# Decay sums read back as broadcast rows from DRAM, paired state buffers, one bias product, and two blocks of products in the other order

## What was changed

- The running sums of all chunks are transposed once, copied to SBUF, stored to DRAM, and read back for each tile, broadcast over all 128 partitions (rows, two buffers). ScalarE reads these rows; dAU, the row products and their waits are gone.
- The states have two sets of buffers; the last state of a tile is written where the next tile starts, with no copy between.
- The gates are written twice, so that the bias product of the middle layer has a contraction of 32 rows with high and low parts of the bias in one matrix: one product for each chunk in place of two.
- In TensorE's order the output products of the scan's second head (SSD 6) stand ahead of the last down-projection products of the middle layer (MOE 4).
- Two buffers of the second phase (h1_hi, h1_lo) now share space with Wd_hi and Wd_lo, and yT with rows.

```diff
@@ order of the work in a round, TensorE
-    ((MOE, 4, 2), (SSD, 6, 1)),
+    ((SSD, 6, 1), (MOE, 4, 2)),
@@ SyncE
+            def load_rows(t):
+                if t >= 2:
+                    sp_.wait_ge(s_exp, 2 * (t - 1))
+                sp_.dma_start(rows[t % NB][:], cs_d[CH * t:CH * (t + 1), :, :].partition_broadcast(P)
+                              ).then_inc(s_rows[t % NB], 16)
             for t in range(NT):
                 tile(t, t % NB)
+                if t == 0:
+                    sp_.wait_ge(s_csT, 1)
+                    sp_.dma_start(cs_d.rearrange("n h q -> (n h) q"), csT[:]).then_inc(s_csd, 16)
+                    sp_.wait_ge(s_csd, 16)
+                    load_rows(0)
+                if t + 1 < NT:
+                    load_rows(t + 1)
@@ router, gates written twice (g16 is now [P, CH, 2, 2 * NE], gT [4 * NE, TILE])
-            st.then(dve, V.tensor_copy, g16[:, :, 0:NE], g[:])
+            st.then(dve, V.tensor_copy, g16[:, :, :, 0:NE], twice(g[:]))
-            st.then(dve, V.tensor_tensor, g16[:, :, NE:2 * NE], g[:], g16[:, :, 0:NE].bitcast(F32),
+            st.then(dve, V.tensor_tensor, g16[:, :, :, NE:2 * NE], twice(g[:]), g16[:, :, :, 0:NE].bitcast(F32),
                     ALU.subtract)
@@ TensorE, ssd
-                    pe.wait_ge(s_dAU, 2 * t + h + 1)
-                    if h == 1:
-                        if t >= 1:
-                            pe.wait_ge(s_yd, 2 * t)
-                    else:
-                        if t >= 3:
-                            pe.wait_ge(s_G, t - 2)
-                        if t >= 1:
-                            pe.wait_ge(s_state.sem, s_state.per * t)
-                    pe.matmul(ps[(2, 5)[h]][:, :], ones, dAU[:, h, :, :], start=True, stop=True
-                              ).then_inc(s_ssd, 1)
...
                     pe.wait_ge(s_Bw, 2 * t + h + 1)
                     if h == 0:
-                        pe.wait_ge(s_exp, 2 * t + 2)
+                        if t == 0:
+                            pe.wait_ge(s_p0["act"], 4)
+                        if t >= 1:
+                            pe.wait_ge(s_state.sem, s_state.per * t)
+                        if t >= 3:
+                            pe.wait_ge(s_G, t - 2)
...
-                        mm = pe.matmul(ps4[5][:, c, :], state[:, h, c, :], Cs[:, h, c * P:(c + 1) * P],
+                        mm = pe.matmul(ps4[5][:, c, :], state[b][:, h, c, :], Cs[:, h, c * P:(c + 1) * P],
@@ TensorE, moe
                     pe.wait_ge(s_yd, 2 * min(t + 2, NT))
-                    pe.wait_ge(s_exp, 2 * min(t + 3, NT))
...
-                        pe.matmul(ps4[5][:, c, :], gT[:, q], bu_r[:, 0, :], start=False, stop=False)
-                        mm = pe.matmul(ps4[5][:, c, :], gT[:, q], bu_r[:, 1, :], start=False, stop=True)
+                        mm = pe.matmul(ps4[5][:, c, :], gT[:, q], bu_r[:], start=False, stop=True)
@@ TensorE, once, after the sums of the decays
-                pe.wait_ge(s_p0["act"], 4)
+                pe.wait_ge(s_p0["act"], 3)
+                pe.transpose(ps[4][0:H * NCHUNK, P:2 * P], cols[:, :, :, K_CS].rearrange("p n h -> p (n h)"), ident
+                             ).then_inc(s_p0["pe"], 1)
@@ ScalarE
-                    act.wait_ge(s_ssd, 10 * t + (S_ROW0, S_ROW1)[k])
+                        act.wait_ge(s_rows[b], 16 * (t // NB + 1))
...
-                        ins = S.activation(E[:, k, c, :], ps4[(2, 5)[k]][:, c, :], ACT.Relu, scale=-1.0,
+                        ins = S.activation(E[:, k, c, :], rows[b][:, c, k, :], ACT.Relu, scale=-1.0,
                                            bias=cur[b][:, c, k, K_CS:K_CS + 1])
                     ins.then_inc(s_cs, 1)
-                    S.activation(Cs[:, k, :], ps[(2, 5)[k]][0:N, :], ACT.Exp)
+                    S.activation(Cs[:, k, :].rearrange("p (c q) -> p c q", c=CH), rows[b][0:N, :, k, :], ACT.Exp)
...
+                act.wait_ge(s_p0["pe"], 3)
+                S.activation(csT[:], ps[4][0:H * NCHUNK, P:2 * P], ACT.Copy).then_inc(s_csT, 1)
@@ VectorE (carry is one [N, H, P], state is a pair)
-                    s_state.inc(V.tensor_copy(state[:, :, 0, :], carry[t // (NT // NB)][:]))
-                    yield
+                    if t == NT // NB - 1:
+                        V.memset(state[1 - b][:, :, 0, :], 0.0).then_inc(s_zero, 1)
...
+                    after = carry[:, h, :] if (t + 1) % (NT // NB) == 0 else state[1 - b][:, h, 0, :]
                     for c in range(CH):
                         s_state.wait(dve)
                         s_state.inc(V.scalar_tensor_tensor(
-                            out=state[:, h, c + 1, :] if c + 1 < CH else carry[t // (NT // NB)][:, h, :],
-                            in0=state[:, h, c, :],
+                            out=state[b][:, h, c + 1, :] if c + 1 < CH else after,
+                            in0=state[b][:, h, c, :],
@@ GpSimd, decays
-                pool.wait_ge(s_cur, t + 1)
-                for h in range(H):
-                    if t >= 1:
-                        pool.wait_ge(s_ssd, 10 * (t - 1) + (S_ROW0, S_ROW1)[h])
-                    L.tensor_tensor(dAU[:, h, :, :], tri.unsqueeze(1).to_broadcast([P, CH, P]),
-                                    cur[b][:, :, h, K_DA:K_DA + 1].to_broadcast([P, CH, P]), ALU.mult
-                                    ).then_inc(s_dAU, 1)
```

More of the change, by code:

```diff
@@ L44 @@
 C_TOK = C_E + NE
-C_COLS = C_TOK + TC
+C_HALF = C_TOK + TC
+C_COLS = C_HALF + 2
 class Steps:
@@ L166, in build_kernel @@
 def build_kernel(nc, x, xT, W_inT, conv_w, conv_b, A_log, dt_bias, D_skip, W_outT, w_gate, WdT, bd,
-                 Wu, bu, Wq, router_wT, w1T, w2T, bias, const, sel, pad, out, wd, xs_d, ys_d):
+                 Wu, bu, Wq, router_wT, w1T, w2T, bias, const, sel, pad, out, wd, cs_d, xs_d, ys_d):
     ctx = ExitStack()
@@ L190, in build_kernel @@
         Wu_sb = sb("Wu_sb", [P, M0, P])
-        bu_sb = sb("bu_sb", [2 * NE, P])
+        bu_sb = sb("bu_sb", [4 * NE, P])
         Wq_sb = sb("Wq_sb", [P, P])
@@ L203, in build_kernel @@
         tokid = const_sb[:, C_TOK:C_TOK + TC]
+        first, second = (const_sb[0:4 * NE, C_HALF + k:C_HALF + k + 1] for k in range(2))
         Win_hi, Win_lo = sb("Win_hi", [P, 640], F32R), sb("Win_lo", [P, 640], F32R)
@@ L209, in build_kernel @@
         sel_r = sb("sel_r", [2 * NE, M0 * P + NE], F32R)
-        bu_r = sb("bu_r", [2 * NE, 2, P], F32R)
+        bu_r, bu_hi, bu_lo = sb("bu_r", [4 * NE, P], F32R), sb("bu_hi", [4 * NE, P], F32R), sb("bu_lo", [4 * NE, P])
         dtv = sb("dtv", [P, NCHUNK, H])
@@ L232, in build_kernel @@
         cur = [sb(f"cur{b}", [P, CH, H, 5]) for b in range(NB)]
-        dAU = sb("dAU", [P, H, CH, P])
+        rows = [sb(f"rows{b}", [P, CH, H, P]) for b in range(NB)]
+        csT = sb("csT", [NCHUNK * H, P])
         E = sb("E", [P, H, CH, P])
@@ L238, in build_kernel @@
         M = E
-        state = sb("state", [N, H, CH, P])
-        carry = [sb(f"carry{b}", [N, H, P]) for b in range(NB)]
+        state = [sb(f"state{b}", [N, H, CH, P]) for b in range(NB)]
+        carry = sb("carry", [N, H, P])
         yd = xs
@@ L265, in build_kernel @@
                   ("d", [P, CH]), ("e2", [P, CH]), ("g", [P, CH, NE]), ("sum", [P, CH]))]
-        g16 = sb("g16", [P, CH, 2 * NE], F32R)
-        gT = sb("gT", [2 * NE, TILE], F32R)
+        g16 = sb("g16", [P, CH, 2, 2 * NE], F32R)
+        gT = sb("gT", [4 * NE, TILE], F32R)
         Gr = sb("Gr", [P, NE])
@@ L305, in build_kernel @@
         h1 = [acc[:, 0, :], acc[:, 1, :], raw[:, 0, 0:TILE], raw[:, 1, 0:TILE]]
-        h1_hi = [x_hi[0][:], x_hi[1][:], Win_hi[:, 0:TILE], sb("h1_hi3", [P, TILE], F32R)[:]]
-        h1_lo = [x_lo[0][:], x_lo[1][:], Win_lo[:, 0:TILE], sb("h1_lo3", [P, TILE], F32R)[:]]
-        yT = [dAU[:, b, :, :].rearrange("p c q -> p (c q)") for b in range(2)]
+        h1_hi = [x_hi[0][:], x_hi[1][:], Win_hi[:, 0:TILE], Wd_hi[:]]
+        h1_lo = [x_lo[0][:], x_lo[1][:], Win_lo[:, 0:TILE], Wd_lo[:]]
+        yT = [rows[0][:, :, :, :].rearrange("p c h q -> p (c h q)")[:, b * TILE:(b + 1) * TILE] for b in range(2)]
         ysb = [E[:, b, :, :] for b in range(2)] + [v[:, h, :].rearrange("p (c q) -> p c q", c=CH)
@@ L334, in build_kernel @@
         s_xhi, s_xlo = sem("s_xhi"), sem("s_xlo")
-        s_cur, s_dAU = sem("s_cur"), sem("s_dAU")
+        s_cur = sem("s_cur")
+        s_csT, s_csd, s_rows = sem("s_csT"), sem("s_csd"), [sem(f"s_rows{b}") for b in range(NB)]
         s_proj = sem("s_proj")
@@ L345, in build_kernel @@
         s_ssd = sem("s_ssd")
-        S_TX0, S_ROW0, S_TX1, S_ROW1, S_TB, S_SC, S_INC0, S_INC1, S_Y0, S_Y1 = range(1, 11)
+        S_TX0, S_TX1, S_TB, S_SC, S_INC0, S_INC1, S_Y0, S_Y1 = range(1, 9)
         s_cs = sem("s_cs")
@@ L351, in build_kernel @@
         s_xdt, s_Bw, s_M = sem("s_xdt"), sem("s_Bw"), sem("s_M")
-        s_state = Steps(sem("s_state"), 1 + CH * H)
+        s_zero = sem("s_zero")
+        s_state = Steps(sem("s_state"), CH * H)
         s_yd, s_yg = sem("s_yd"), sem("s_yg")
```

(59 more changed lines are left out.)

2 lines of the change are left out of this document (1 added, 1 removed).

## What the kernel has to compute

```python
x = _layernorm(x + mamba2(x))          # in-projection, 4-tap convolution, SiLU, chunked scan, gate, out-projection
x = _layernorm(x + moe8(x))            # 8 adapters of width 64, the best 2 of each token, weighted by a softmax
x = _layernorm(x + attention(x))       # q k^T v without softmax, so x (x^T x) with W_q
x = _layernorm(x + experts(x))         # 8 experts of width 512, the best 2 of each token
# in the scan, cs = cumsum(dt * A) over a chunk, for each head:
Y_diag = einsum(C, B, tril(exp(cs_q - cs_k)), dt, x)      # within a chunk
states = einsum(B, exp(cs_last - cs), dt, x)              # what a chunk adds to the state
Y_off  = einsum(C, state_before, exp(cs_q))               # what the earlier chunks give
# in moe8:
y = relu(x @ Wd[e] + bd[e]) @ Wu[e] + bu[e];  out = sum_e gate_e * 0.5 * y_e
```

## Baseline

| what | value |
|---|---|
| time, median of 3 runs | 666.03 us (665.57 to 666.22) |
| profiled execution, its own time | 667.91 us |
| span of the profiled execution | 666.1 us |
| mean granted TensorE clock over the span | 0.854 of full speed |
| busy: TensorE, VectorE, ScalarE, GpSimd | 522.8, 429.5, 368.8, 344.9 us |
| chain that ended last, TensorE, GpSimd, VectorE, ScalarE | 43%, 19%, 15%, 6% |
| output products of the middle layer (line 916) on that chain | 6% |
| 512 KB load of staged weights, issue to landing | 4.6 us |

### Its profile

How to read it: one execution, slowest core, us unless ns; L and a number is a source line. 1 busy time by engine, 2 the same in 40 slices (tenths; PEclk the granted TensorE clock), 3 DMA queues, 4 the chain that set the end, 5 groups by cost and what they waited for, 6 DMA issues and landing times.

```text
span 666.1 us, 9067 instructions
## 1 busy us (share of the span) xinstructions
PE 522.8 (78%) x2614; PEld 406.4 (61%) x2614; DVE 429.5 (64%) x1208; ACT 368.8 (55%) x735; POOL 344.9 (52%) x426
## 2 busy tenths in 40 slices
PE   3667799999999998785876896899969996785500
PEld 2645577767777767574745774688747885564300
DVE  3838788888888887677241488866654665464333
ACT  3253645566666655551130486598965985665404
POOL 0264644564646463753774061377000677777774
PEclk9678787999898999797565699899997997887855
DMA  7221505050405050400112544599736785653252
GB/s 239 72 63 41 176 8 177 9 176 8 160 9 177 8 177 9 146 1 12 41 50 92 174 161 134 171 299 299 233 125 219 249 248 166 188 195 118 76 173 79
DMA packets 30656, 85.93 MB, mean 129 GB/s; under 512 B 6608, under 2 KB 7008, under 8 KB 29232
## 3 DMA queue, kind: packets, MB, share of 16 engines
q1 hardware_dynamic: 25616, 75.00, 35.1%
q0 software_dynamic: 4992, 10.36, 4.8%
HBM read 61.62 MB, written 30.79 MB: 139 GB/s over the span
## 4 chain that ended last, share of the span: by engine, by line
PE 43%; POOL 19%; DVE 15%; issue 13%; ACT 6%; DMA 2%; SPq 0%; DVEq 0%; POOLq 0%; ACTq 0%
POOL y_back L1823 9%; PE ps L916 6%; PE ps L410 4%; PE ps L411 3%; PE ps L412 3%; PE ps L853 3%; POOL xs L1836 2%; PE ps L821 2%; ACT x L579 2%; PE ps L794 2%; DVE acc L1361 2%; PE ps L1042 2%; POOL rstdln L571 2%; PE ps L1039 2%; PE ps L1040 1%
## 5 line engine op out<-in xcount | busy, mean ns | idle before, releaser
L1814 POOL DMA_INDIRECT x_sorted<-x,pos x64 | 62.9, 983 | 50.9 <-DVE le L69 23.7
L1823 POOL DMA_INDIRECT y_back<-z,did x44 | 44.4, 1010 | 65.8 <-DVE z L1578 53.5
L1617 DVE TENSOR_TENSOR x_lo<-acc,x_hi 128x512 fp32r<-128x512 f32 x60 | 41.1, 685 | 42.8 <-ACT x_hi L1269 42.8
L579 ACT ACTIVATE x<-x,shiftln,rstdln 128x128 f32<-128x128 f32 x80 | 32.9, 488 | 57.8 <-POOL shiftln L573 57.8
L1361 DVE SCALAR_TENSOR_TENSOR acc<-raw,convw_sb,acc 128x512 f32<-128x512 f32 x72 | 60.5, 843 | 6.5 <-ACT raw L1133 5.2
L410 PE MATMUL ps<-wst,stage 128*128 128x512 f32 x120 | 52.4, 437 | 0.0
L411 PE MATMUL ps<-wst,stage 128*128 128x512 f32 x120 | 49.8, 415 | 0.0
L412 PE MATMUL ps<-wst,stage 128*128 128x512 f32 x120 | 49.8, 415 | 0.0
L916 PE MATMUL ps<-Wu_sb,h 128*128 128x128 f32 x256 | 44.0, 324 | 5.2 <-DVE h L1472 5.2
L916 PEld LDWEIGHTS ps<-Wu_sb,h 128*128 128x128 f32 x256 | 38.1, 227 | 10.3 <-DVE h L1472 7.1
L1265 ACT ACTIVATE acc<-ps,bsel 128x512 f32<-128x512 f32 x60 | 42.0, 700 | 2.0 <-PE ps L412 2.0
(11 more groups left out here) (279 smaller groups left out, 1595.0 us busy)
## 6 DMA issues: line engine op xcount, KB each, us to landing
stage<-w_split SPq DMA_DIRECT2D x60, 512.0 KB, 4.6
w_split<-wst SPq DMA_DIRECT2D x8, 1024.0 KB, 10.2
xg<-x_sorted SPq DMA_DIRECT2D x30, 264.0 KB, 3.2
x_sorted<-in_pad SPq DMA_DIRECT2D x6, 1056.0 KB, 8.4
y_back<-z SPq DMA_DIRECT2D x9, 256.0 KB, 2.9
wraw<-in_w1T SPq DMA_DIRECT2D x8, 256.0 KB, 8.3
wraw<-in_w2T SPq DMA_DIRECT2D x8, 256.0 KB, 10.3
x_sb<-in_x SPq DMA_DIRECT2D x8, 256.0 KB, 2.8
```

The lines of the kernel that those rows point to most:

```text
L579: ins = nc.scalar.activation(x[:, c, :], x[:, c, :], ACT.Identity, scale=stats[k][t % len(stats[k])][2][:, c:c + 1], bias=shift[k][t % len ...
L1617: V.tensor_tensor(h1_lo[i], h1[i], h1_hi[i].bitcast(F32), ALU.subtract).then_inc(s_hlo, 1)
L1814: L.indirect_dma_start(xs_d[b][:, :], bass.IndirectOffsetOnAxis(ap=pos[b][:, k, c:c + 1], axis=0), x3[b][:, c, :], None).then_inc(s_scat, 16)
L1823: L.indirect_dma_start(ys_d[b][:, :], bass.IndirectOffsetOnAxis(ap=did[n % RD][:, c:c + 1], axis=0), ysb[n % RY][:, c, :], None).then_inc( ...
```

## Forecast, written ahead of the run

TensorE was taken to bound a round of about 33 us (busy 31.97 of 33.23). Five rounds -4, first two rounds -2, last tiles -4, start +3 gave -7 us: 659 us, range 647 to 671.

## Timing with the edit

Faster: a run takes 0.5% less time than it did.

Over 20 executions of each, alternating on the same chips, the changed kernel took 664.36 us and the kernel before 666.97 us (medians): a ratio of 0.995, 95% interval 0.9932 to 0.9967, so about 3 us faster, where 7 us were forecast. Its profiled execution took 662.99 us with a span of 661.3 us.

The account below looks back on a forecast made before the run.

Parts of the forecast that it names:

- the other part: Everything in the change but the reorder: 17 us off, the 3 us later start already counted.
- The cost of the reorder: Before the tail's transposes: TensorE stands still some 2.4 us where it waited 0.7, 2 us lost in each of five rounds.
- Work taken off TensorE there is worth nearly its own length: Rounds with both layers in flight, about 94 to 254 us: 2.8 us of TensorE a round, worth nearly that much.
- The row products: Two fp32 products taken off each tile on TensorE: 2.1 us a round.
- the next bound: In the same rounds, work off TensorE pays down to VectorE's busy time, 28.5 us a round.
- The bias products: Four of eight short products go on TensorE; their weight loads stood for 0.7 us a round.
- The start and the first rounds: Store to DRAM and broadcast load make the start 3 us later; the first two rounds, without tail, gain 1 us each.
- The last tiles: At the end, where the clock is low and row and bias products cost double: about 4 us gained.
- The rival named in the prediction: Idle time before the tail's transposes delays VectorE's router steps too; five rounds 1 us longer, 674 us; slower had chance 0.20.

## Looking back

### Why the prediction was partly wrong

**What happened, in short.** The kernel became 3 us faster, not 7: 664.36 us lies in the range of 647 to 671 us, but the gain is under half of the forecast. Two parts work against each other: without the new order of TensorE's products the change takes 11 to 13 us off (ratios 0.9833 and 0.9806 in two runs), and the new order takes 7 to 10 us of that back (ratio 0.995 with it). That is the main cause of the small gain. In the kernel before, the new order alone costs 13 us (679.48 against 666.24). The prediction had this loss at 10 us; what it had wrong is the other part, 17 us where 11 to 13 were measured.

**The cost of the reorder: total and queue as forecast, place and way not.** The prediction said that with the scan's output products ahead of the middle layer's last down-projections, the activation of these (0.71 us) and the four layer norm activations (1.66 us) would stand open before the tail's transposes, TensorE would wait 2.4 us in place of 0.7, and five rounds would lose 2 us each, 10 us. The wait measured 2.31 us, and the whole loss 7 us by medians and 8 to 10 by ratios. But at equal clock a round is only 0.3 us longer with the new order (32.23 against 31.95 us at 0.95), since TensorE's later wait for the gate product, 0.85 us with the old order, goes when the longer one comes. From the first tail's transposes to the tail's last products the new order costs 3.0 us (234.32 us against 231.35 and 231.32). With the norm alone moved ahead of those activations on ScalarE, and the new order kept, this stretch is 231.83 us long and the kernel took 658.53 us. So that queue on ScalarE makes 2.5 of these 3.0 us. (The clock granted in the stretch was 0.83 with the new order and 0.85 in the other three traces, which is part of the 3.0 us.)

The rest of the 7 us goes with the clock. None of the 20 executions of the changed kernel was granted more than 0.854 on average, six of ten with the old order had 0.857 to 0.862 and took 651.3 to 658.5 us; at 0.850 to 0.853 the two kernels are 2.5 us apart (663.2 us over seven executions and 660.7 over two). That the total came near the forecast 10 us is therefore in part luck: 2 us a round by idle time is not what happened.

**The step that failed is the first one: "Work taken off TensorE there is worth nearly its own length."** From it came 14 us for five rounds, and 17 us for everything but the reorder, the 3 us of the start already taken off. Measured were 11 to 13. The row products are the mis-sized term. With the rows from DRAM and the two sets of states alone the kernel took 663.12 us against 667.88, 4 to 5 us for 17 us of products, and a round at the full granted clock went from 32.40 to 31.52 us for 2.1 us of work. In the kernel before, the first row product stands where TensorE would otherwise wait for GpSimd's product with the gate, which ends at 197.04 us, and the out-projection follows at once:

```profile
195.77 1.27 POOL L1774 TENSOR_TENSOR z<-xs,z 128x512 f32<-128x512 f32 x1 [2.13 <-DVE xs L1434]
...
195.99 1.10 PE L794 MATMUL ps<-dAU,const_sb 128*128 128x512 f32 x2
197.09 2.05 PE L853 MATMUL ps<-Wout_sb,z 128*128 128x128 f32 x16
```

With the row products gone, in a round at the full clock, two waits stand in their place:

```profile
196.43 2.05 PE L869 MATMUL ps<-Wout_sb,z 128*128 128x128 f32 x16 [0.85 <-POOL z L1789]
...
199.59 0.72 PE L919 MATMUL ps<-gT,sel_r 16*128 16x512 f32 x2 [0.24 <-ACT gT L1220]
```

TensorE's 96% busy share hid that the round was nearly as long on another way, through VectorE's queue. The prediction took VectorE's busy time, 28.5 us, as the next bound; but VectorE's work does not lie evenly. In the kernel with the old order it has no idle time from the first router step (these steps pick the best 2 adapters of each token, and wait for TensorE's router products) to the end of the skip addition (D x, added to the scan's output) 10.2 us later. The convolution and the statistics of a layer norm lie in between:

```profile
212.49 0.19 DVE L618 COPY ralg<-ps 128x32 f32<-128x32 f32 x1 [0.34 <-PE ps L891]
...
221.98 0.74 DVE L1457 SCALAR_TENSOR_TENSOR xs<-xs,small_sb,ps 128x512 f32<-128x512 f32 x1
```

Then GpSimd multiplies with the gate (1.27 us), and only then can the out-projection run. As many unread products put back into that kernel made it 5 to 7 us slower, 0.6 us a round at equal clock. In the stretch named above 10.5 us of row products were worth 3.5 us when they went and 7.9 us when they were put back, with the lower clock (0.84 against 0.85) in the second number: neither is their own length.

The bias products are mis-sized too. The prediction took the 0.7 us of their weight loads; TensorE's busy time fell by 0.4 us a round, and with this part of the change alone a round at the full clock takes 32.41 us against 32.40, as two waits got longer by as much.

**The clock was left out.** The four rounds from the first tail on take 132.03 us where they took 132.18, though TensorE is busy for 4.9 us less. The granted clock is 0.95, 0.90, 0.90, 0.95 in place of 1.00, 0.95, 0.95, 1.00: in the third round about 6 us run at the 1.2 GHz level, where it was about 3. In each kernel, rounds of equal work differ by what the clock grants: with the old order 31.95 us at 0.95 and 33.5 at 0.90. The Trainium skill ("TensorE: Matmul & The Clock Gate", "A second HAM failure mode: psum-queue depth-cycling") tells of a bf16 kernel in which TensorE is idle very briefly but often between groups of products, and its clock swings between the two levels. The traces here, of fp32 products, show such a swing in rounds of every one of these kernels, with waits of at most 2.31 us. They don't tell which kernel gets the lower clock: products put back left it at 0.90, and the norm moved ahead left it at 0.95, 0.90, 0.90, 0.95. What sets it in a round is open; only the new order in the kernel before shows a strong fall, to 0.86 with rounds of 37.32 us.

**The start and the first rounds.** 3 us were expected for the way through DRAM; the store took 1.77 us, the broadcast load 4.20, and the first decay matrix came 2.4 us later. Yet the first tail began 4.9 us earlier, where the prediction had 1 us later in sum. The other kernels' first tails began between 122.44 and 131.03 us without a pattern that fits their edits, and the same kernel twice at 127.40 and 122.44, with 0.79 and 0.82 of the clock granted up to there; so one trace does not size this term. In this pair of traces the surprise made up for the four rounds that gained nothing where 3 us were forecast: that the sum ended within 4 us is luck in this too.

**The last tiles.** 4 us were expected at the low clock, 2.3 us were gained between the last full round and the tail's last products; with the old order it was 4.8 us in one trace, so here too the new order takes half. The chain of the changed kernel runs there over GpSimd's scatters, which the prediction did not look at:

```profile
315.86 1.08 POOL x_sorted L1833
317.24 0.96 POOL x_sorted L1833
```

Ten of them stand on it between 315.86 and 329.50 us. In the kernel before the output products of the middle layer were on the chain in this stretch. While the scatters are on the chain, less work for TensorE does not shorten it.

**The rival named in the prediction** (a longer wait that holds VectorE's router steps too, five rounds 1 us longer, 674 us) did not come. Its condition did in part: VectorE stands still 1.53 us before the G sum, with the last router steps behind it, where it stood 0.17 us with the old order; but a round got only the 0.3 us longer. The 679.48 us of the new order in the kernel before are not this rival either: at the full clock its round is 1.3 us longer, and of the 12 us that four rounds lose, 8 fall in the two that were granted 0.86 of the clock.

### What to carry to other kernels

A busy share of 96% on one engine does not make its work worth its length: look for the second longest way round the loop, along the queues and not by busy time, and ask which wait the work to be removed now covers. Putting unread work of the same size in is a cheap test, but removing and adding need not cost the same (3.5 and 7.9 us here for 10.5 us of products). Before two blocks of one engine's program change places, follow each block's result through the next engine's queue; here the consumer's queue held the urgent norm behind the moved block, and moving it there gave back 2.5 of the 3.0 us that the new order costs from the first tail's transposes to the tail's last products. Compare rounds at equal granted clock, compare a stretch that repeats from trace to trace, and take more than one execution before a difference of a few us in one stage is read as an effect.

### What the hardware showed beyond what was expected

- The executions of one kernel (the change with the old order) lay between 651.26 and 665.13 us, the shorter ones at the higher mean granted clock (0.857 to 0.862, against 0.847 to 0.853). In its profiled ones a round was 31.95 us at a granted clock of 0.95 and 33.4 to 33.5 at 0.90, with the same instructions.
- A round with more TensorE work did not get a higher clock: 0.90 in four rounds running, in three of them with TensorE busy for 32.8 of 34.06 us.
- Reading the decay rows from SBUF in place of PSUM costs ScalarE little: the 128x128 activation takes 389 ns where it took 367 (medians), and four in a row 1.27 us where they took 1.14.
